# Expert tiles taken in the order in which they begin, with the combination laid between the expert slots

**Profiler page.** How to read it: one execution, slowest core, us unless ns; L and a number is a source line. 1 busy time by engine, 2 the same in 40 slices (tenths; PEclk the granted TensorE clock), 3 DMA queues, 4 the chain that set the end, 5 groups by cost and what they waited for, 6 DMA issues and landing times. The chain is left out here.

```text
span 1032.2 us, 27544 instructions
## 1 busy us (share of the span) xinstructions
PE 898.0 (87%) x7519; PEld 720.8 (70%) x7520; DVE 809.8 (78%) x2304; ACT 724.2 (70%) x1792; POOL 577.1 (56%) x770
## 2 busy tenths in 40 slices
PE   2469999999999999999999989841999999999474
PEld 1357777776776776777777766531999999999421
DVE  2559899899899899899999878775566767676278
ACT  4657898887887888878886645641667676767356
POOL 8001345456666667668668666773466666666400
PEclk9568999999999999999999989965999999999799
DMA  2145454435544545445345445163333333332186
GB/s 56 31 114 127 112 116 119 113 84 138 131 115 119 125 120 127 121 124 140 94 126 126 127 119 145 40 142 96 91 102 88 100 87 98 90 95 73 52 252 192
DMA packets 138083, 115.25 MB, mean 112 GB/s; under 512 B 18401, under 2 KB 126565, under 8 KB 137969
## 3 DMA queue, kind: packets, MB, share of 16 engines
q1 hardware_dynamic: 120304, 92.23, 35.5%
q0 software_dynamic: 8640, 16.93, 5.1%
q10 hardware_dynamic: 9024, 4.73, 1.6%
HBM read 61.12 MB, written 52.58 MB: 110 GB/s over the span
## 5 line engine op out<-in xcount | busy, mean ns | idle before, releaser
L585 POOL TENSOR_SCALAR_AFFINE_SELECT b_PT<-b_PT 128x256 f32<-128x256 f32 (+1 forms) x384 | 194.3, 521 | 196.5 <-ACT b_PT L780 192.9
L1095 DVE TENSOR_REDUCE b_m_neg<-b_ps_m 128x2 f32<-128x512 f32 (+1 forms) x384 | 256.0, 679 | 41.2 <-PE b_ps_m L1515 23.1
L780 ACT ACTIVATE b_PT<-b_ps_s 128x512 f32<-128x512 f32 x384 | 223.9, 598 | 56.0 <-PE b_ps_s L1491 27.8
L1844 POOL DMA_INDIRECT results<-e_Y,e_X x142 | 159.9, 1126 | 103.1 <-DVE e_Y L1914 54.9
L1872 ACT ACTIVATE e_h<-e_ps,e_bb 128x256 f32<-128x256 f32 x284 | 111.5, 474 | 73.3 <-PE e_ps L1945 72.3
L625 POOL DMA_INDIRECT slots<-c_pay,b_pos x128 | 128.0, 1000 | 41.8 <-issue 30.4
L1953 PE MATMUL e_ps_y<-c_w,e_h 128*128 x1136 | 139.5, 276 | 0.0
L1953 PEld LDWEIGHTS e_ps_y<-c_w,e_h 128*128 128x128 f32 x1136 | 133.5, 193 | 0.0
L1515 PE MATMUL b_ps_m<-c_QK 128*128 128x256 f32 x512 | 120.9, 325 | 0.0
L1494 PE MATMUL b_ps_s<-c_QK 128*128 128x512 f32 x256 | 117.4, 468 | 1.3 <-ACT b_PT L780 1.2
L1508 PE MATMUL b_ps_m<-c_QK 128*128 128x128 f32 x512 | 97.1, 314 | 0.0
(11 more groups left out here) (217 smaller groups left out, 2120.5 us busy)
## 6 DMA issues: line engine op xcount, KB each, us to landing
c_QK<-qk_scr SPq DMA_DIRECT2D x128, 192.0 KB
qk_scr<-b_qk_hi SPq DMA_DIRECT2D x64, 256.0 KB, 2.7
e_X<-slots SPq DMA_DIRECT2D x71, 130.0 KB, 2.3
qk_scr<-b_qk_lo SPq DMA_DIRECT2D x32, 256.0 KB, 2.9
f_G<-results SPq DMA_DIRECT2D x32, 256.0 KB, 3.8
a_X<-in_L_attn_x_dram SPq DMA_DIRECT2D x16, 256.0 KB, 6.5
x<-a_X SPq DMA_DIRECT2D x16, 256.0 KB, 2.3
b_X<-x SPq DMA_DIRECT2D x32, 128.0 KB, 5.7
```

The costliest lines, as they stand in the source:

```text
L585: nc.gpsimd.affine_select(out=tri, in_=tri, compare_op=ALU.is_ge, fill=0.0, base=0, pattern=[[0, tri.shape[1]], [1, P]], channel_multiplie ...
L780: nc.scalar.activation(PT[:, g % 2, q % 3], ps_s[:, q % 2], ACT.Exp, scale=HD ** -0.5).then_inc(s_e, 1)
L1095: nc.vector.tensor_reduce(out, scores, AX.X, ALU.max, negate=True).then_inc(s_red, 1)
L1844: nc.gpsimd.indirect_dma_start(dram["results"][:, :], bass.IndirectOffsetOnAxis(X[:, j.of(NB_X), u, D:D + 1].bitcast(u32), 0), Y[:, n, u, ...
```

**Timings so far.**

- time, median of 3 runs: 1031.73 us (1030.87 to 1035.67)
- profiled execution: its own time, its span: 1033.93 us, 1032.2 us
- mean granted clock of TensorE, share of full speed: 0.944
- busy share of the span: PE, DVE, ACT, POOL: 87%, 78%, 70%, 56%
- `layers`: start to about 712 us
- `run_experts`, 71 slots: about 712 to 975 us
- `combine`, 16 groups: about 975 to 1032 us

**Reference program.**

```python
x = x + cell(layernorm(x))                 # L0_attn: a gated recurrence over T = 256 steps
xn = layernorm(x)                          # x: (32, 256, 128), so 8192 tokens of 128
o = attention(xn) @ w_o                    # 16 heads of 8, causal
h = layernorm(xn + o, g1, b1)
topv, topi = top_k(softmax(h @ wg), 2)     # each token goes to 2 of 8 experts
topv = topv / topv.sum(-1)
y = gelu(h @ w1[e] + bb1[e]) @ w2[e] + bb2[e]      # D = 128, F = 512
out = x + layernorm(h + sum_over_the_two(topv * y), g2, b2)
```

**Patch.** The slots are no longer sorted by expert but by the batch of sequences in whose course a tile gets its first rows; the tables of slots come from counts kept for each of the 13 batches (104 segments of batch and expert), turned by two pairs of small matmuls, with the preparation of the first weights between them. The number of slots stays 71, and every slot still copies its expert's weights. `REACH[g]` is the number of slots behind which all results of group g are there: 15, 15, 23, 23, 31, 31, 39, 39, 45, 51, 51, 55, 59, 63, 67, 71. The stage `combine` is gone. Its work for group g is spread over slots from `SUM_AT[g]` on: 20, 23, 28, 31, 36, 39, 44, 47, 50, 56, 59, 62, 65, 68, 72, 76. The two results are added on VectorE instead of TensorE, the root is a power on GpSimd instead of logarithm and exponential on ScalarE, the last sum runs on GpSimd, and the store is issued by SyncE. The residual rows are loaded and given their bias four tiles at a time instead of one. The loop over slots, with its counts in registers, is written out in full.

```diff
+NB_G = 6
+SEGS = NQB * E
+REACH = [2 * (LAST[BATCH_OF[2 * g + 1]] + 1) + E - 1 for g in range(NTILE // 4)]
...
             def tables():
 
-                base_now = base[:, len(BATCHES) % 2]
-                nc.vector.tensor_copy(base_i[:, :], base_now).then_inc(s_base, 1)
-                dve.wait_ge(s_fills, 2)
-                dve.wait_ge(s_s, 12 * B)
-                nc.vector.tensor_tensor(count[:, :, 0], base_now, origin[:, :], ALU.subtract).then_inc(s_step, 1)
+                nc.vector.tensor_copy(base_i[:, :], base[:, NQB]).then_inc(s_base, 1)
+                dve.wait_ge(s_fills, 5)
+                nc.vector.tensor_tensor(count[:, :, :], base[:, 1:NQB + 1], origin[:, :, :].to_broadcast([P, NQB, E]), ALU.subtract).then_inc(s_step, 1)
                 dve.wait_ge(s_step, 1)
-                nc.vector.tensor_tensor(full[:, :, :], count[:, :, :].to_broadcast([P, E, ROOM]), starts[:, :, :].to_broadcast([P, E, ROOM]), ALU.is_gt).then_inc(s_step, 1)
+                nc.vector.tensor_tensor(apart[:, :], count[:, :, :].rearrange("p q e -> p (q e)"), ident[:, 0:SEGS], ALU.mult).then_inc(s_step, 1)
                 dve.wait_ge(s_step, 2)
-                nc.vector.tensor_reduce(n_tiles[:, :], full[:, :, :], AX.X, ALU.add).then_inc(s_step, 1)
+                nc.vector.tensor_reduce(count_col[:, :], apart[:, :], AX.X, ALU.add).then_inc(s_step, 1)
                 dve.wait_ge(s_step, 3)
-                nc.vector.tensor_tensor_scan(ends[:, :], ones_f[:, 0:E], n_tiles[:, :], 0.0, ALU.mult, ALU.add).then_inc(s_step, 1)
-                nc.vector.tensor_scalar(skip[:, 0, :], n_tiles[:, :], -1.0, float(REGION), ALU.mult, ALU.add).then_inc(s_step, 1)
-                dve.wait_ge(s_step, 5)
-                nc.vector.tensor_tensor(past[:, :, :], ends[:, :].unsqueeze(1).to_broadcast([P, SLOTS, E]),
-                                        tiles[:, :].unsqueeze(2).to_broadcast([P, SLOTS, E]), ALU.is_le).then_inc(s_step, 1)
+                nc.vector.tensor_scalar(open_col[:, :], starts[:, :], count_col[:, :], None, ALU.is_lt).then_inc(s_step, 1)
+                dve.wait_ge(s_step, 4)
+                nc.vector.tensor_reduce(n_col[:, :], open_col[:, :], AX.X, ALU.add).then_inc(s_step, 1)
+
+            def segments():
+
+                dve.wait_ge(s_segs, 1)
+                nc.vector.tensor_tensor(seg_col[:, :], ps_m[:, 0, 0:2], go_col[:, :], ALU.add).then_inc(s_step, 1)
                 dve.wait_ge(s_step, 6)
-                nc.vector.tensor_tensor(moved[:, :, :], past[:, :, :], skip[:, :, :].to_broadcast([P, SLOTS, E]), ALU.mult)
-                nc.vector.tensor_reduce(tile_f[:, 0, :], past[:, :, :], AX.X, ALU.add).then_inc(s_step, 1)
-                dve.wait_ge(s_step, 7)
-                nc.vector.tensor_reduce(tile_f[:, 1, :], moved[:, :, :], AX.X, ALU.add).then_inc(s_step, 1)
-                nc.vector.tensor_scalar(kept["tile_e"][:, :], tile_f[:, 0, :], float(E - 1), None, ALU.min)
+                nc.vector.tensor_scalar(past[:, :], tiles[:, :], seg_col[:, 0:1], None, ALU.is_ge).then_inc(s_step, 1)
+
+            def slots():
+
+                dve.wait_ge(s_table, 1)
+                nc.vector.tensor_tensor(tile_f[:, :], ps_m[0:1, 1, 0:SLOTS], tiles[0:1, :], ALU.add).then_inc(s_step, 1)
+                nc.vector.tensor_copy(kept["tile_e"][:, :], ps_m[0:1, 1, SLOTS:2 * SLOTS])
                 dve.wait_ge(s_step, 8)
-                nc.vector.tensor_tensor(tile_f[:, 2, :], tile_f[:, 1, :], tiles[:, :], ALU.add).then_inc(s_step, 1)
-                dve.wait_ge(s_step, 9)
-                nc.vector.tensor_scalar(kept["tile_at"][:, :], tile_f[:, 2, :], float(E * REGION), None, ALU.min)
+                nc.vector.tensor_scalar(kept["tile_at"][:, :], tile_f[:, :], float(E * REGION), None, ALU.min)
...
                 if s == LAST[-1] + ROUTE_LAG:
                     tables()
-                    for e in range(E):
+                    low(0)
+                    low(1)
+                    segments()
+                    low(2)
+                    low(3)
+                    slots()
+                    for e in range(4, E):
...
+                if s == LAST[-1] + ROUTE_LAG:
+                    pe.wait_ge(s_fills, 5)
+                    pe.wait_ge(s_red, 12 * B)
+                    pe.wait_ge(s_step, 5)
+                    nc.tensor.matmul(ps_m[:, 0, 0:1], band_end[:, :], n_col[:, :], start=True, stop=True)
+                    nc.tensor.matmul(ps_m[:, 0, 1:2], band_go[:, :], n_col[:, :], start=True, stop=True).then_inc(s_segs, 1)
+                    pe.wait_ge(s_step, 7)
+                    nc.tensor.matmul(ps_m[0:1, 1, 0:SLOTS], seg_col[0:SEGS, 1:2], past[0:SEGS, :], start=True, stop=True)
+                    nc.tensor.matmul(ps_m[0:1, 1, SLOTS:2 * SLOTS], e_col[0:SEGS, :], past[0:SEGS, :], start=True, stop=True).then_inc(s_table, 1)
...
+def combine_slots():
+
+    at = []
+    for g in range(GROUPS):
+        soonest = REACH[g] + 5
+        if at:
+            soonest = max(soonest, at[-1] + (3 if at[-1] < SLOTS else 1))
+        at.append(soonest)
+    return at
+
+
+SUM_AT = combine_slots()
+LOAD_AT = [max(REACH[g] + NB_X, SUM_AT[g] + 4) for g in range(GROUPS)]
+STATS_AT = [c + 1 for c in SUM_AT]
+MEANS_AT = [c + 2 for c in SUM_AT]
+ROOT_AT = [c + 2 for c in SUM_AT]
+NORM_AT = [c + 3 for c in SUM_AT]
+GAIN_AT = [c + 5 for c in SUM_AT]
+XB_AT = [min(c - 1, SLOTS - 3 + g - 14) for g, c in enumerate(SUM_AT)]
+LAST_AT = [c + 5 for c in SUM_AT]
+STORE_AT = [c + 14 for c in SUM_AT]
+END = max(STORE_AT) + 1
...
+            def residual(g):
+                wait(sync, s_x1[g % 2], 16 * (g // 2))
+                sync.dma_start(kept["x1"][:, 4 * g:4 * g + 4, :], x1_t[:, 4 * g:4 * g + 4, :]).then_inc(s_x1[g % 2], 16)
+
+            def results(g):
+                n = g % NB_G
+                last = REACH[g] - 1
+                for j in range(last - NB_E + 1, last + 1):
+                    sync.wait_ge(s_out[j % NB_E], 32 * (j // NB_E) + 32)
+                wait(sync, s_store[n], 16 * (g // NB_G))
+                for k in range(TOPK):
+                    sync.dma_start(G[:, n, k], r_t[:, k, 4 * g:4 * g + 4, :]).then_inc(s_res[n], 16)
+
+            def store(g):
+                n = g % NB_G
+                sync.wait_ge(s_last, g + 1)
+                sync.dma_start(out_t[:, 4 * g:4 * g + 4, :], G[:, n, 1]).then_inc(s_store[n], 16)
+
+            for s in range(END + 8):
+                if s < SLOTS:
+                    rows(s)
+                if s >= NB_X and s % 4 == 0 and (s - NB_X) // 4 < GROUPS:
+                    residual((s - NB_X) // 4)
+                for g in range(GROUPS):
+                    if STORE_AT[g] == s:
+                        store(g)
+                    if LOAD_AT[g] == s:
+                        results(g)
...
+            def scatter(j):
+                n = j % NB_E
+                pool.wait_ge(s_y, j * SUB + SUB)
                 for u in range(SUB):
-                    nc.gpsimd.indirect_dma_start(dram["results"][:, :], bass.IndirectOffsetOnAxis(X[:, j.of(NB_X), u, D:D + 1].bitcast(u32), 0),
...
+            def root(g):
+                m = g % 2
+                pool.wait_ge(s_mv, g + 1)
+                wait(pool, s_norm, 4 * (g - 1))
+                nc.gpsimd.tensor_scalar(var[:, m], mv[:, m, :, 1], LN_EPS, None, ALU.add).then_inc(s_var, 1)
+                pool.wait_ge(s_var, g + 1)
+                nc.gpsimd.tensor_tensor(rstd[:, m], var[:, m], power[:, :], ALU.pow).then_inc(s_rstd, 1)
+
+            def last(g):
+                n = g % NB_G
+                pool.wait_ge(s_gain, g + 1)
+                pool.wait_ge(s_xb, g + 1)
+                nc.gpsimd.tensor_tensor(G[:, n, 1], G[:, n, 0], kept["x1"][:, 4 * g:4 * g + 4, :], ALU.add).then_inc(s_last, 1)
+
+            for s in range(END):
+                if s < SLOTS:
+                    scatter(s)
+                for g in range(GROUPS):
+                    if ROOT_AT[g] == s:
+                        root(g)
+                    if LAST_AT[g] == s:
+                        last(g)
...
+            def norm(g, ts):
+                m, n = g % 2, g % NB_G
+                act.wait_ge(s_sh, g + 1)
+                for t in ts:
+                    nc.scalar.activation(G[:, n, 1, t, :], G[:, n, 0, t, :], ACT.Identity, bias=shift[:, m, t:t + 1],
+                                         scale=rstd[:, m, t:t + 1]).then_inc(s_norm, 1)
...
+                    if NORM_AT[g] == s:
+                        norm(g, (0, 1))
+                    if NORM_AT[g] + 1 == s:
+                        norm(g, (2, 3))
...
+            def sums(g):
+                n = g % NB_G
+                dve.wait_ge(s_res[n], 32 * (g // NB_G) + 32)
+                nc.vector.tensor_tensor(G[:, n, 0], G[:, n, 0], G[:, n, 1], ALU.add).then_inc(s_sum, 1)
+
+            def stats(g):
+                m, n = g % 2, g % NB_G
+                dve.wait_ge(s_sum, g + 1)
+                wait(dve, s_mv, g - 1)
+                for t in range(4):
```

(229 more changed lines are left out.)

180 lines of the change are left out of this document (27 added, 153 removed).

**Outcome.** The kernel now needs 5.4% more time.

The changed kernel takes 1087.63 us (median of 4 runs, 1086.02 to 1090.53) against 1032.14 us in the same comparison: 1.0535 times as long, 95% interval 1.0501 to 1.0569. The profiled execution has a span of 1085.9 us (1032.2 before), with a mean granted clock of 0.914 (0.944 before).

The account below looks back on a forecast made before the run. The prediction took TensorE to set the pace in the expert stage, with a separate combination stretch behind it. From 1031.7 us it took 43 for that stretch and 2 for tables, added 5 for stalls: 991 us, range 980 to 1004.

Parts of the forecast that it names:

- The stretch behind the slots goes, a gain of 43: Combination after the slots: of 61.7 us behind the last scatter, some 19 us remain, a gain of 43.
- the last group's own path: Tail: only the last group's scatter, load, sums, root, normalizations and store remain after the last scatter, some 19 us.
- 4.5 us until its scatter has landed: Tail: time from the last scatter's issue until it has landed and the last group's load can start, about 4.5 us.
- The 4 us for the load: Tail: loading the last group's results takes about 4 us, with 247 GB/s cited from the profile.
- Three terms: Tail: root on GpSimd about 1 us, last sum on GpSimd about 1.3, store about 3.
- The stalls are 0.3 us a group, about 5 us: Slots: absorbing the combination's work costs 0.3 us a group, about 5 us, including GpSimd's sums beside VectorE's copies.
- The sum: Whole kernel: 1031.7 - 43 - 2 + 5 = 991.7 us; slot work was weighed against free engine time.
- The way to the other side: Slots: unusable VectorE slack and GpSimd's sums cost 45 us, about 1034; chances 0.02 within 0.5%, 0.01 slower.
- The shorter tables give back about 2 us: Head of the expert stage: shorter slot tables save about 2 us more.

**Why the prediction was wrong.**

**Main cause.** The prediction was 991 us, with 980 to 1004; the changed kernel took 1087.6 us against 1032.1. What made it slower is a wait that the layout of the combination builds in, not the amount of its work. VectorE's shift of a group stands right behind the result rows of a slot, and the root it needs stands on GpSimd behind the scatter of those very rows (in 8 of the 13 cases behind a last sum too). For scatter, sum and root VectorE stands still for 4.4 to 5.7 us, ScalarE with it, and the gelu for TensorE is behind them in ScalarE's order: TensorE waited 65.4 us in 13 stalls. With shift, normalization, gain and last sum placed two slots later, and nothing else changed, the kernel took 1011.7 us. With the root alone put ahead of the scatter it took 1027.2 us.

**"The stretch behind the slots goes, a gain of 43" held in size, and by its path only in part.** From VectorE's last result rows to the end there are 23.2 us instead of 65.8: 42.6 gained. The forecast let the last group's own path alone remain, with 4.5 us until its scatter has landed and 4 for its load, so that its sum would begin 8.5 us behind the last scatter. It began 8.0 behind it, but for another reason. The load was issued 1.9 us behind that scatter, and VectorE took up the sum without waiting for it. It was late because it was busy with the groups before: three groups went one after the other through root, shift, normalization, gain and last sum, 5.3 us each. That this chain came out as long as the path in the forecast is luck. The 4 us for the load don't follow from the 247 GB/s named for them either: two loads of 256 KB take 2.1 us at that rate, and a load landed 3.3 us after its issue here. Three terms stood on no row: the root took 0.25 + 1.04 us where 1 was put, the last sum 1.3 as put, and 3.1 us stand behind the last sum where 3 were put for the store.

**"The stalls are 0.3 us a group, about 5 us" is the step that failed.** The slots ended 96.3 us later. TensorE waited 65.4 us in 13 stalls, the longest 5.4, and most of the other 30 is work at the lower clock after them: around one stall the clock fell from 1.00 to 0.50 and the two slots cost 5.4 us of waiting and 2.9 us of slower matmuls. The sum compared VectorE's and ScalarE's added busy time with their free time, which is a bound on throughput. It followed no dependency of the combination through the engines' orders, although the place of each step was in the diff: the root at slot c + 2 and the shift at c + 3, where VectorE works on result rows one slot behind, so that GpSimd's step c + 2 begins only when VectorE is already at the end of its step c + 3. The two are a slot apart by number and not at all in time.

**The way to the other side was named for the wrong reason.** It had every group delay the slots by its added busy time, 45 us in all, to 1034 us. With all this work in place but the normalization later the kernel was about 2% faster than before, and in the slow slots of the changed kernel VectorE was busy 11.0 of 20 us on average, less than the 13.7 before. (Its 1034 leaves out the 2 us that the sum takes off for the tables; with them it is 1032.) GpSimd's sums did hold up VectorE, as it feared, but rarely: three sums of VectorE took 2.2 us instead of 0.68 beside one of GpSimd's, and with GpSimd's sum cut to 4 columns none did.

**GpSimd's own load was left out of the sum.** The prediction priced GpSimd's root and last sum in the tail, and in the slots only what its sums do to VectorE. With the normalization two slots later there are still 20 us over the forecast (1011.7 against 991). There GpSimd is busy 32 of 40 us plus its issue gaps, a scatter and its gap take 1.45 us, and four slots with a group come to 14.2 us of GpSimd against TensorE's 13.8. VectorE waited 14.0 us for loads of results while the slots ran and 9.5 behind them, and the low halves behind those waits made TensorE wait 9.2 us. That GpSimd's load is the cause of the remainder is argued and not shown; too few slots between a group's scatters and its sum would make the same waits. Cutting the last sum to 4 columns in the slow kernel gave 9 us (1078.7), which only says that it counts as part of the long wait. The Trainium skill, "GPSIMD Engine Reference", section "4.1 Engine selection", has VectorE for elementwise sums and calls GpSimd about half as fast with two inputs; the trace agrees, with 1.29 us for the 128x512 sum on GpSimd and 0.68 on VectorE.

**"The shorter tables give back about 2 us" did not come.** VectorE was done with tables and weights at 705.2 us instead of 709.5, but GpSimd's last scatter into the experts' rows ended at 708.5 instead of 707.4, and the first transposition began at 718.2 instead of 717.5. That transposition waited for the load of the first rows, so VectorE's work was not what ended last there. The start also differs from trace to trace: it came at 719.2, 720.0 and 722.4 us in the three changed variants, whose program up to there is the same.

**What to carry to other kernels.**

When work is laid between the steps of a pipeline, write down for each of its steps what every engine does just before it, counting the steps by which engines lag behind each other: a producer placed "one slot earlier" on an engine that runs a slot late is no earlier at all. Free busy time on each engine says only that the work can fit. A wait on an engine that isn't the bottleneck is paid nearly in full (5.4 of 5.7 us here) once the bottleneck's input stands behind it in that engine's order, and on TensorE again in the clock; what gave most of it back here, 76 us, was two more slots of distance.

**What the runs showed of the hardware.**

- After a stall of 5.4 us TensorE was granted half its clock (0.50) while it already worked again: 16 matmuls of the second product took 3.78 us, against 1.95. With the root ahead of the scatter, and so stalls of at most 2.3 us, the mean clock of the slots was 0.97, and 0.87 with the long ones.
- A wide sum on VectorE (128x512, two tiles of f32) took 0.68 us, and 2.2 us in each of three cases that overlapped a sum of the same size on GpSimd. With GpSimd's sum cut to 4 columns all 16 took 0.66 to 0.69 us.
- One indirect scatter on GpSimd took 0.97 us in many cases, and up to 1.9 us in slots that held a combination, against at most 1.46 in the slots of the kernel before. At the end of the stage before the slots one took 3.08 us, beside a run of wide VectorE operations; the kernel before shows 0.96 to 1.13 us in the same place. What makes the difference wasn't tried.
